# Bidirectional decayed sums and a binary-weight product on one core: two turns of parked sums, the turn of the last tile and one copy in other places, and small preparation work moved off VectorE

## The edit

Four things are moved; no arithmetic on the full-width data is altered.

1. In the tail, `early_turn(6)` and `early_turn(7)`, which stood behind `opened(0)` and `opened(1)`, stand ahead of each of them. The two calls of `sixth` become one.
2. In step 30 (`LAST + 6`) TensorE's turn of tile 31 stands behind `early_turn(1)` and `begun(6, 0, 4)`, no longer ahead of `early_turn(1)`.
3. In the same step ScalarE's `early_copy(2)` stands ahead of the exponentials of tile 31 (`exps`), no longer behind them.
4. In the prologue the copy of the decays to PSUM goes to ScalarE, ahead of its first exponential, and the gains and the caps go to GpSimd, where the caps take three instructions instead of two. VectorE waits for the decays just ahead of its first scan.

```diff
@@ gpsimd, prologue
+            pool.wait_ge(s_dve, 2)
+            pool.tensor_scalar(gain[:, :], tf[:, :], 0.2 / HI_SCALE / (C * SIGN), 0.8 / HI_SCALE / (C * SIGN),
+                               ALU.mult, ALU.add).then_inc(s_gain, 1)
+            pool.wait_ge(s_lscl, 2)
+            pool.wait_ge(s_scl, 1)
+            pool.tensor_tensor(iscl[:, :], iscl[:, :], scl[:, :], ALU.mult).then_inc(s_iscl, 1)
+            pool.wait_ge(s_iscl, 1)
+            pool.tensor_scalar(iscl[:, :], iscl[:, :], CAP - 1.0, None, ALU.add).then_inc(s_iscl, 1)
+            pool.wait_ge(s_iscl, 2)
+            pool.tensor_tensor(capped[:, :], iscl[:, :], lscl[:, :], ALU.add).then_inc(s_capped, 1)
@@ tensor, step 30
                     begun(5, 0, 4)
-                    k_turn(n + 1, 1 - p)
                     early_turn(1)
                     pe.wait_ge(st["early_ev"], 3)
                     begun(6, 0, 4)
+                    k_turn(n + 1, 1 - p)
                     early_turn(2)
@@ tensor, tail
             opened(6, CT - 3)
+            early_turn(6)
             done(pe, "own", N - 1)
             opened(0, CT - 3)
+            early_turn(7)
             opened(1, CT - 3)
-            early_turn(6)
-            sixth(0, 1, 2)
-            early_turn(7)
-            sixth(4, 6, 7)
+            sixth(0, 1, 2, 4, 6, 7)
@@ scalar, prologue
+            act.wait_ge(s_dve, 4)
+            act.copy(dec_ps, dec[:, :]).then_inc(s_decays, 1)
             act.wait_ge(s_const, 3)
@@ scalar, step 30
+                if n == LAST + 6:
+                    early_copy(2)
                 if n == LAST + 7:
                     early_copy(5)
...
                 if n == LAST + 6:
-                    early_copy(2)
                     early_evac(4)
@@ vector, prologue
-            link(dve.tensor_copy(dec_ps, dec[:, :]))
             link(dve.reciprocal(back[:, :], scl[:, :]))
...
-                dve.tensor_scalar(gain[:, :], tf[:, :], 0.2 / HI_SCALE / (C * SIGN), 0.8 / HI_SCALE / (C * SIGN),
-                                  ALU.mult, ALU.add).then_inc(s_gain, 1)
-
-            def caps():
-
-                dve.wait_ge(s_lscl, 2)
-                link(dve.tensor_tensor(iscl[:, :], iscl[:, :], scl[:, :], ALU.mult))
-                dve.scalar_tensor_tensor(capped[:, :], iscl[:, :], CAP - 1.0, lscl[:, :], ALU.add, ALU.add)\
-                   .then_inc(s_capped, 1)
@@ vector, step 0, behind the product that makes own
                 if n == 0:
-                    caps()
+                    dve.wait_ge(s_decays, 1)
                 forward(E, n, "d")
```

More of the change, by code:

```diff
@@ L172, in bi_wkv_binary_ffn @@
         csum_ps = prod[:, 1, 0:B]
-        s_par, s_cond, s_id, s_rows, s_wub, s_csum, s_every, s_ew, s_eew, s_ecs, s_const, s_ucol, s_dve, s_osc, s_gain = (
+        s_par, s_cond, s_id, s_rows, s_wub, s_csum, s_every, s_ew, s_eew, s_ecs, s_const, s_ucol, s_dve, s_osc, s_gain, s_decays, s_iscl = (
             sem(a) for a in ("s_par", "s_cond", "s_id", "s_rows", "s_wub", "s_csum", "s_every", "s_ew", "s_eew", "s_ecs",
-                             "s_const", "s_ucol", "s_dve", "s_osc", "s_gain"))
+                             "s_const", "s_ucol", "s_dve", "s_osc", "s_gain", "s_decays", "s_iscl"))
         k_in, w_in, num_in = ([sem(f"{a}{p}") for p in range(2)] for a in ("k_in", "w_in", "num_in"))
```

## What the kernel has to compute

```python
tf    = sigmoid(sum(time_emb, -1))[:, None, None]
decay = exp(-exp(w))[None, :] * (0.5 + 0.5 * tf[:, :, 0])   # (batch, channel)
ek    = exp(minimum(k, 30));  ekv = ek * v
# a_t = a_{t-1} * decay + ekv_t,  b_t = b_{t-1} * decay + ek_t, over time:
nf, df = scan(forward);  nb, db = scan(backward)
euk   = exp(minimum(u + k, 30))
num   = nf + nb - ekv + euk * v
den   = df + db - ek + euk
base  = sigmoid(r) * num / maximum(den, 1e-8) * (0.8 + 0.2 * tf)
bw    = where(weight >= 0, 1, -1) * mean(abs(weight), 1)    # (1024 out, 1024 in)
out   = x + einsum('bsi,oi->bso', base, bw) + bias
```

## Where the time went without the edit

| | |
|---|---|
| Time, median of 3 runs | 486.5 us (486.44 to 486.7) |
| The profiled execution's own time | 486.49 us |
| Its span in the trace | 484.7 us |
| VectorE (DVE) busy | 467.7 us, 96% |
| ScalarE (ACT) busy | 406.7 us, 84% |
| GpSimd (POOL) busy | 375.0 us, 77% |
| TensorE matmul (PE) busy | 356.3 us, 73% |
| Weight loads (PEld) busy | 216.4 us, 45% |
| Chain that ended last | POOL 32%, ACT 27%, issue 21%, PE 16%, DVE 3% |

### Profiler output for the unedited kernel

How to read it: one execution, slowest core, us unless ns; L and a number is a source line. 1 busy time by engine, 2 the same in 40 slices (tenths; PEclk the granted TensorE clock), 3 DMA queues, 4 the chain that set the end, 5 groups by cost and what they waited for, 6 DMA issues and landing times.

```text
span 484.7 us, 5476 instructions
## 1 busy us (share of the span) xinstructions
PE 356.3 (73%) x1831; PEld 216.4 (45%) x1835; DVE 467.7 (96%) x349; ACT 406.7 (84%) x452; POOL 375.0 (77%) x214
## 2 busy tenths in 40 slices
PE   2433353534449697799599788879799999989995
PEld 2333353424335354355355444445454555544442
DVE  5999999999999999999999999999999999999896
ACT  3877799899989879998998999999999888997510
POOL 0047968977796877888798698889899989998364
PEclk9997657566668998899989899989999999999999
DMA  7898799999987849899979979988898895997259
GB/s 207 228 289 266 172 289 299 285 280 327 261 213 166 232 98 205 175 205 186 216 125 179 231 171 209 195 197 186 162 166 116 139 157 106 149 209 133 43 89 260
DMA packets 101716, 94.75 MB, mean 195 GB/s; under 512 B 2972, under 2 KB 93368, under 8 KB 101176
## 3 DMA queue, kind: packets, MB, share of 16 engines
q0 software_dynamic: 31440, 35.66, 48.3%
q1 hardware_dynamic: 68152, 57.70, 37.9%
q10 hardware_dynamic: 2096, 1.05, 0.8%
HBM read 60.83 MB, written 37.75 MB: 203 GB/s over the span
## 4 chain that ended last, share of the span: by engine, by line
POOL 32%; ACT 27%; issue 21%; PE 16%; DVE 3%; DMA 0%; SPq 0%; DVEq 0%; ACTq 0%; POOLq 0%
POOL wkv L412 12%; PE sT L511 4%; POOL out_dram L383 4%; POOL acts L371 4%; PE prod L511 4%; ACT x_nat L1006 3%; POOL acts L365 3%; POOL terms L435 3%; POOL wkv L420 3%; ACT terms L785 3%; ACT rec L828 3%; POOL wkv L395 3%; ACT euk L789 3%; ACT rec L830 2%; ACT L1009 2%
## 5 line engine op out<-in xcount | busy, mean ns | idle before, releaser
L511 PE MATMUL prod<-acts,sgn 128*128 128x512 f16 x624 | 145.9, 388 | 0.0
L1128 DVE TENSOR_TENSOR_SCAN terms<-cols,y_start,terms 128x1024 f32<-128x1024 f32 x63 | 144.7, 2337 | 1.1
L1114 DVE TENSOR_TENSOR_SCAN terms<-cols,terms 128x1024 f32<-128x1024 f32 x64 | 142.8, 2271 | 0.0
L412 POOL TENSOR_TENSOR wkv<-euk,rec 128x1024 f32<-128x1024 f32 x31 | 81.1, 2617 | 25.5 <-ACT rec L830 25.5
L395 POOL TENSOR_TENSOR wkv<-wkv,terms 128x1024 f32<-128x1024 f32 x30 | 72.5, 2417 | 28.8 <-DVE wkv L1141 28.8
L511 PEld LDWEIGHTS prod<-acts,sgn 128*128 128x128 f16 x624 | 62.5, 100 | 68.6 <-issue 6.0
L420 POOL TENSOR_TENSOR wkv<-wkv,rec 128x1024 f32<-128x1024 f32 x31 | 76.8, 2478 | 1.2 <-ACT wkv L934 1.2
L474 PE MATMUL sT<-ident,x_nat 128*128 128x128 f32 x208 | 36.4, 333 | 34.1 <-DVE wkv L1141 22.3
L474 PE MATMUL yT<-ident,y_fm 128*128 128x128 f32 x224 | 34.8, 278 | 22.6 <-ACT o_nat L816 17.5
L474 PE MATMUL kT<-ident,k_nat 128*128 128x128 f32 x248 | 41.7, 324 | 12.7 <-DVE own L1157 12.7
L365 POOL TENSOR_TENSOR acts<-wkv,rec 128x1024 f16<-128x1024 f32 x18 | 46.3, 2572 | 2.8 <-ACT rec L839 2.8
(11 more groups left out here) (137 smaller groups left out, 651.2 us busy)
## 6 DMA issues: line engine op xcount, KB each, us to landing
out_dram<-in_x_dram SPq DMA_DIRECT2D x32, 512.0 KB, 8.2
terms<-own POOLq DMA_DIRECT2D x31, 512.0 KB, 5.5
k_nat<-in_fside_BxSxS_dram SPq DMA_DIRECT2D x30, 512.0 KB, 7.0
x_nat<-in_x_dram SPq DMA_DIRECT2D x26, 512.0 KB, 4.4
out_dram<-o_nat POOLq DMA_DIRECT2D x24, 512.0 KB, 9.1
y_fm<-in_L_ffn_weight_dram SPq DMA_DIRECT2D x8, 512.0 KB, 8.3
out_dram<-in_L_ffn_bias_dram POOLq DMA_DIRECT2D x8, 512.0 KB, 8.9
x_end<-in_x_dram SPq DMA_DIRECT2D x6, 512.0 KB, 8.2
```

What stands on the lines that cost most here:

```text
L412: pool.tensor_tensor(W, euk[1 - p][:, :], R, ALU.mult).then_inc(st["chk"], 1)
L511: ins = pe.matmul(made_in(u), view[:, c, m % CT * P:m % CT * P + P], acts[:, part, m // CT % 2 * CT + c, h * H:(h + 1) * H], start=(part = ...
L1114: dve.tensor_tensor_scan(buf, d, buf, 0.0, ALU.mult, ALU.add).then_inc(st["F" + kind], 1)
L1128: dve.tensor_tensor_scan(buf[:, ::-1], d, buf[:, ::-1], y_start[:, i:i + 1], ALU.mult, ALU.add)\
```

## Forecast, written ahead of the run

VectorE was taken to bound the kernel from the first product to the last step, TensorE in the tail. Prologue 0.46 us plus tail 0.53 us made 1.0 us less, to 485.5 us, range 484.8 to 486.4.

## On the chip

New time over old: 0.997, so close to no change.

| | before | after |
|---|---|---|
| Time, median of 7 runs | 486.5 us (486.44 to 486.91) | 485.15 us (484.87 to 485.3) |
| Profiled execution: span | 484.7 us | 483.4 us |

The ratio is 0.997, 95% interval 0.996 to 0.998: 1.35 us faster. Three stretches make up the 1.3 us of span: 0.34 us up to the opened results, 0.68 us in TensorE's tail, 0.28 us behind the last arithmetic.

A forecast was written before the change was run, and what follows sets the result against it.

The forecast's parts named there:

- the main cause: Tail: with the eighth turn some 3.5 us sooner, VectorE's 1.10 us wait goes and the last tile is ready 1.1 us sooner.
- TensorE's queue as the next limit: Tail, ahead of the ended results: TensorE's own queue of products takes over as limit, so 0.53 us of 1.10 count.
- Prologue: 0.46 us forecast: Prologue: first product 0.13 us sooner, first scan 0.33 us sooner; a gapless VectorE should carry these 0.46 us to the last step.
- without the gains' instruction: Prologue, VectorE: with the gains moved away the first product starts about 0.13 us sooner (8.61 instead of 8.74).
- taking the decays' copy off VectorE: Prologue: removing this 0.20 us copy gives nothing, since an idle time of 0.31 us ended by ScalarE's exponential follows it.
- The caps' 0.32 us: Prologue, VectorE: without the caps the first scan starts about 0.33 us sooner (11.01 instead of 11.34).
- Step 30: no effect, as forecast: Step 30: tile 31's turn and the copy move within slack; TensorE's opened results still wait for the same evacuation.
- The slower end that the prediction named: Gapless tail: the earlier start meets transfers or a lower TensorE clock and the tail stretches, 487.6 us; slower had chance 0.06.

## Review

### Why the prediction was right, and where it was off

Forecast were 485.5 us in 484.8 to 486.4, a sum of 1.0 us less; measured 485.15, 1.35 us less. The direction and the main cause held, one term was too large, one too small, and one was missing. That the sum came so close is in part luck: the prologue was counted 0.14 us too high and TensorE's tail 0.15 too low, and these two cancel.

**The main cause is the earlier turns of the last two parked sums.** ScalarE works its queue in order, and the quotient of the last tile stood behind the parked copy that waits for the eighth turn. With that turn behind one opened result, no longer behind two and the first half of the sixth tiles, the copy came at 449.84 us instead of 453.63, and VectorE's wait of 1.10 us went. With this part alone the kernel took 485.52 us against 486.63, 1.11 us less (interval 0.6 to 1.5) where the whole change gave 1.35.

**TensorE's queue as the next limit: right.** The prediction let only TensorE's 0.53 us of idle time ahead of the ended results count, not VectorE's 1.10. In the changed kernel TensorE runs without a gap into the ended results and starts them 0.7 us after VectorE's half of the last tile is there (459.73 against 459.01). With ten products (2.16 us) left out of that queue, TensorE waited for VectorE again and ended only 0.50 us sooner: the two limits lie about half a microsecond apart.

**Size of that term: too small by 0.15 us.** A stop costs more than its idle time. Eight products took 1.89 us after the stop of 0.53 us, and 1.73 in a queue without a gap, as the chain of waits counts them: 0.53 + 0.16 = 0.69, and TensorE's part of the gain was 0.68 in the changed kernel and 0.69 with the two turns alone. The Trainium skill ("TensorE: Matmul & The Clock Gate", "Step-by-step: what each phase is for") says that the drain of one matmul overlaps the fill of the next, and that an isolated one cannot hide it; the 0.16 us here agree in kind.

**Prologue: 0.46 us forecast, 0.32 there.** The step that failed is that without the gains' instruction (0.17 us, counted as 0.13) the first product would start sooner. It started at 8.75 us against 8.74, since ScalarE's exponential of u + k, for which VectorE then waits, ends at 8.62; that wait was hidden behind the instruction. That taking the decays' copy off VectorE would give nothing was a reading of the same kind and came out right (idle 0.54 instead of 0.31 us). The caps' 0.32 us were real, and a VectorE without gaps carried them to step 31 in the changed kernel (0.34 there). With the small prologue work moved and nothing else the kernel took 486.47 against 486.63 us, with an interval from 0.6 us less to 0.2 us more, and in its profiled execution VectorE lost the head start at tiles 24 and 25: at tiles 22 and 23 sixteen products of TensorE had taken 6.17 us instead of 3.62, mostly at a granted clock of 0.50 (1.2 GHz), and ScalarE was late behind them. So the size in the mean is open between nothing and 0.3 us; that the changed kernel gains 0.24 us more than the two turns alone (1.35 and 1.11 us, each against the kernel before that was measured beside it) fits, and does not prove it.

**Missing: the last stores, 0.28 us.** The prediction ended its sum at the last arithmetic. GpSimd's last adding stores, 512 KB each, stand in its queue behind additions of the parked sums (`join`), the first of which waits for VectorE's second half of the last tile; the ended results that they store are ready earlier. So the last of them moved by 1.44 us (471.57 to 470.13) while TensorE's end moved by 1.02. The plain stores of 512 and 256 KB that come next then landed in 4.3 and 3.3 us instead of 4.7 and 3.6, and the last ones of 128 KB, which meet those, in 2.6 instead of 3.0. The stretch behind the last addition follows the lead of the last adding store's issue over the end of that addition (one execution each, spans rounded to 0.1 us):

| kernel | lead, us | behind the last addition, us |
|---|---|---|
| changed, GpSimd's last three adding stores 1.0 us later by a memset | 9.22 | 3.86 |
| before, only the prologue's work moved | 9.74 | 3.41 |
| before | 9.74 | 3.39 |
| before, only the two moves of step 30 | 9.75 | 3.45 |
| changed, ten products of an opened result left out | 9.76 | 3.41 |
| before, only the two turns earlier | 10.08 | 3.18 |
| changed | 10.16 | 3.11 |
| changed, without that store | none | 2.42 |

The memset and the removed store change this stretch while TensorE takes the same 40.4 us from the opened results to its end, so the cause is shown; that the delay passes through the plain stores between is read from their landings. The medians agree: the changed kernel gained 1.35 us on the kernel before, with the memset 0.58, and without the last adding store 1.99. The Trainium skill ("DMA: Bandwidth & Descriptors", "Issuing engines are not separate DMA queues") says that transfers issued by different engines run on the same 16 DMA engines and interleave; the runs agree, as leaving out a store that GpSimd issues shortened the landing of those that SyncE issues from 2.6 to 1.9 us.

**Step 30: no effect, as forecast.** With the turn of tile 31 and the copy moved and nothing else, the kernel took 486.67 us against 486.63. The slower end that the prediction named, a tail stretched by transfers or a lower clock, did not come; its 487.6 us were not worked out from a row.

### What to carry to other kernels

Before a small instruction is taken off a busy engine, look for the next wait of the instruction behind it: what another engine ends just after gives back nothing, and the profile before shows no idle time there. Where an in-order queue holds a late, unimportant copy ahead of the chain that ends the kernel, moving what releases that copy was worth here the smaller of two numbers, the wait that goes (1.10 us) and the idle time of the next limit (0.53), plus the restart of a stopped TensorE (0.16). Carry the sum to the last landing: stores issued by an engine that is off the arithmetic chain can hold back the final ones.

### What the runs showed of the hardware

- An adding store of 512 KB issued by GpSimd still costs time at the end of small stores issued nine to ten microseconds later, though its own packets are through by then: it delays the plain stores between. With the last three adding stores issued 1.0 us later the stretch behind the last addition was 0.75 us longer, and without the last of them 0.7 us shorter.
- At about 325 us, at the same place in the program, TensorE's granted clock was 0.50 for a microsecond or more in some executions and 1.00 throughout in others; sixteen products there took 6.17, 5.04, 4.77 or 4.73 us instead of 3.62. Behind the longest of these falls VectorE lost some 0.4 us one to two tiles later, behind the others at most 0.02.
